# Attention with a sorted mixture of experts: output rows sent tile by tile, the seventh batch's outputs read ahead of a sorted group

**Profiler page.** The page is one execution under the profiler, slowest core; times in us unless marked ns, Lnnn a source line. Parts: engine busy times, 40 slices in busy tenths (PEclk is TensorE's granted clock), DMA queues, the critical chain, the costliest instruction groups (busy, mean ns, idle before and its releaser), DMA issues.

```text
span 782.9 us, 15402 instructions
## 1 busy us (share of the span) xinstructions
PE 747.8 (96%) x5121; PEld 514.4 (66%) x5121; DVE 566.8 (72%) x1972; ACT 535.7 (68%) x1549; POOL 375.8 (48%) x682
## 2 busy tenths in 40 slices
PE   5899999999999999999999999999999999999963
PEld 3566676666666676667666676667666766667652
DVE  3677758887688758875888758875888678838655
ACT  5677757777577757775777757775777678845410
POOL 5477624555254624553454625462455435424664
PEclk9899999999999999999999999999999999999978
DMA  9996000000000000000000000000000352204301
GB/s 303 306 297 191 2 1 1 3 4 12 1 1 1 15 2 1 3 8 8 2 1 1 15 2 1 1 14 1 2 1 8 81 148 49 83 1 116 83 29 34
DMA packets 22654, 35.78 MB, mean 46 GB/s; under 512 B 2457, under 2 KB 13729, under 8 KB 22576
## 3 DMA queue, kind: packets, MB, share of 16 engines
q1 hardware_dynamic: 20816, 31.64, 14.2%
q0 software_dynamic: 1760, 3.17, 1.3%
HBM read 13.94 MB, written 21.31 MB: 45 GB/s over the span
## 4 chain that ended last, share of the span: by engine, by line
PE 88%; DVE 4%; POOL 3%; issue 2%; ACT 1%; DMA 0%; POOLq 0%; SPq 0%; DVEq 0%
PE bank L545 21%; PE bank L552 20%; PE bank L560 19%; PE bank L522 9%; PE bank L524 8%; PE bank L523 8%; POOL out L502 2%; DVE out_sb L1257 1%; PE bank L579 1%; POOL rstd L496 1%; PE bank L778 1%; PE bank L576 1%; DVE bank L1002 1%; PE bank L807 0%; DMA xT<-in_xT 0%
## 5 line engine op out<-in xcount | busy, mean ns | idle before, releaser
L438 POOL TENSOR_SCALAR probs<-probs,rsums 128x512 f32<-128x512 f32 (+3 forms) x512 | 264.3, 531 | 351.0 <-DVE rsums L1008 350.5
L854 ACT ACTIVATE probs<-bank,negmax 128x512 f32<-128x512 f32 (+3 forms) x512 | 266.0, 527 | 65.8 <-DVE negmax L1002 65.3
L1002 DVE CUSTOM_DVE_ANT_0 bank<-bank,mask 128x512 f32<-128x512 f32 (+3 forms) x512 | 243.1, 507 | 88.5 <-PE bank L545 88.4
L552 PE MATMUL bank<-ident,probs 128*128 128x128 f32 x1280 | 179.5, 279 | 1.7 <-POOL probs L438 1.0
L1016 DVE COPY pT<-bank 128x512 f32<-128x512 f32 (+1 forms) x192 | 123.8, 645 | 75.3 <-PE bank L552 75.3
L552 PEld LDWEIGHTS bank<-ident,probs 128*128 128x128 f32 x1280 | 142.2, 141 | 50.3 <-issue 26.0
L560 PE MATMUL bank<-pT,v_sb 128*64 128x512 f32 (+3 forms) x1024 | 152.0, 439 | 0.1
L860 ACT ACTIVATE pT<-bank 128x512 f32<-128x512 f32 (+2 forms) x192 | 94.3, 491 | 75.3 <-PE bank L552 72.3
L560 PEld LDWEIGHTS bank<-pT,v_sb 128*64 128x64 f32 x1024 | 68.1, 137 | 77.2 <-issue 59.2
L545 PE MATMUL bank<-k_hi,q_lo 64*128 64x512 f32 (+3 forms) x512 | 106.4, 412 | 0.8 <-ACT probs L854 0.8
L854 ACT ACTIVATION_READ_ACCUMULATOR probs<-bank,negmax 128x1 f32 x512 | 104.3, 204 | 0.0
(11 more groups left out here) (168 smaller groups left out, 986.1 us busy)
## 6 DMA issues: line engine op xcount, KB each, us to landing
sorted_rows<-fill SPq DMA_DIRECT2D x1, 16770.0 KB, 61.8
w_tile<-in_experts SPq DMA_DIRECT2D x31, 192.5 KB, 2.5
xs<-sorted_rows SPq DMA_DIRECT2D x31, 64.5 KB, 2.0
xT<-in_xT SPq DMA_DIRECT2D x1, 1792.0 KB, 10.3
w_all<-in_experts SPq DMA_DIRECT2D x1, 1540.0 KB, 6.7
wv_raw<-in_wvT SPq DMA_DIRECT2D x1, 512.0 KB, 4.7
wo_raw<-in_wo SPq DMA_DIRECT2D x1, 512.0 KB, 11.4
out<-out_last SPq DMA_DIRECT2D x2, 256.0 KB, 2.3
```

What stands on the lines that cost most here:

```text
L438: pool.tensor_scalar(rows, rows, rsums[:, par, i, h:h + 1], 1.0, ALU.mult, ALU.mult).then_inc(normed, 1)
L552: last = pe.transpose(t_bank[t_no][:, n * P:(n + 1) * P], probs[:, par, h, at:at + P], ident[:, :])
L854: act.activation(probs[:, par, h, rows_of(i)], s_bank[slot][h][:, 0:w], ACT.Exp, scale=-1.0, bias=negmax[:, par, i, h:h + 1], accum_out=su ...
L1002: dve.tensor_tensor_reduce(out=s, in0=s, in1=mask[:, S - w:S], scale=-1.0, scalar=-MASKED, op0=ALU.add, op1=ALU.min, accum_out=negmax[:, p ...
```

**Old kernel.**

| | before |
|---|---|
| median of the runs | 783.75 us |
| the profiled execution, time | 784.79 us |
| its span | 782.9 us |
| granted TensorE clock, mean | 0.985 |
| TensorE matmuls busy | 747.8 us (96%) |
| VectorE busy | 566.8 us (72%) |
| ScalarE busy | 535.7 us (68%) |
| GpSimd busy | 375.8 us (48%) |

**Task.**

```python
def attn(x, w_q, w_k, w_v, w_o):
    q = einsum('ntc,hdc->nhtd', x, w_q); k = ...; v = ...
    a = einsum('nhtd,nhsd->nhts', q, k) * 64 ** -0.5
    a = where(causal, -inf, a)
    y = einsum('nhts,nhsd->nthd', softmax(a), v).reshape(n, t, -1)
    return y @ w_o

def ffn(x, Wg, bg, W1, b1, W2, b2):
    idx = argmax(softmax(x @ Wg + bg))          # one expert for each token
    h = gelu(einsum('th,ehi->tei', x, W1) + b1)
    y = einsum('tei,eih->teh', h, W2) + b2
    return take_along_axis(y, idx)

x = layernorm(x + attn(x, ...))
x = layernorm(x + ffn(x, ...))
```

**Change tried.** The normalised tiles of a group each count `out_ready` up, and each send waits for its own tile. `finish_last(0)` moves ahead of `second_stats(5)`, and TensorE waits for its first step (`last_step` 1) instead of its fourth. `last_rstd(0)` moves ahead of `second_rstd(5)`, and `store_last(0)` from the end of beat 8 to beat 6, ahead of `finish_rows(5)`.

```diff
             def send_out(n):
-                pool.wait_ge(out_ready, n + 1)
                 for k in group_tiles(n):
+                    pool.wait_ge(out_ready, k + 1)
                     pool.indirect_dma_start(out, bass.IndirectOffsetOnAxis(xs[:, k, C:ROW].bitcast(U32), 0),
...
             for n in range(GROUPS):
+                if n == 5:
+                    last_rstd(0)
                 second_rstd(n)
                 send_out(n)
-                if n == 5:
-                    last_rstd(0)
             last_rstd(1)
...
-                    pe.wait_ge(last_step, 4 * last)
+                    pe.wait_ge(last_step, last)
...
             def finish_rows(n):
                 dve.wait_ge(rstd2_ready, n + 1)
                 for k in group_tiles(n):
-                    last = dve.tensor_scalar(out_sb[:, k, :], r2[:, k, :], aggr2[:, k, 0:1], rstd2[:, k:k + 1],
-                                             ALU.subtract, ALU.mult)
-                last.then_inc(out_ready, 1)
+                    dve.tensor_scalar(out_sb[:, k, :], r2[:, k, :], aggr2[:, k, 0:1], rstd2[:, k:k + 1],
+                                      ALU.subtract, ALU.mult).then_inc(out_ready, 1)
...
             for n in range(1, GROUPS + 1):
+                if n == 6:
+                    finish_last(0)
                 second_stats(n - 1)
                 if n == 1:
                     normalise_last(B - 1)
-                if n == 6:
-                    finish_last(0)
                 mask_all(2 * n - 2)
                 mask_all(2 * n - 1)
...
                     add_bias(n + 1)
+                if n == 6:
+                    store_last(0)
                 finish_rows(n - 1)
-                if n == 8:
-                    store_last(0)
             finish_last(1)
             store_last(1)
```

**Estimate beforehand.** The prediction took GpSimd's cycle of one power operation and four sends per sorted group as the bound. Gains 6.0 + 2.0 less costs 0.3 and 0.7 gave 7.0 us saved: 776.8 us, between 774.5 and 780.0 us.

**After the run.** The kernel now needs 0.67% less time.

| | before | after |
|---|---|---|
| median | 783.75 us (781.77 to 784.47, 5 runs) | 778.52 us (777.39 to 778.67, 5 runs) |
| ratio to before | | 0.9933, 95% interval 0.9917 to 0.9949 |
| profiled execution, time | 784.79 us | 778.60 us |
| its span | 782.9 us | 776.1 us |
| granted TensorE clock, mean | 0.985 | 0.988 |

The kernel became 5.2 us faster by the medians, 0.67%. The change acts only behind the first power operation of the sorted groups.

A forecast was written before the change was run, and what follows sets the result against it.

The forecast's parts named there:

- The pace: In the sorted groups, GpSimd's cycle of one power operation, an idle stretch and four sends sets the pace, 8.0 to 8.3 us.
- The first send sooner: In each sorted group, sending after one of four tiles starts about 0.8 us sooner; eight groups give 6.0 us.
- TensorE's release: Ahead of group 5's statistics, TensorE comes up to 11 us earlier; only GpSimd's 1.98 us idle before group 6 counts.
- The half clock: After TensorE's 6.50 us wait, the half clock nearly vanishes; first sixteen matmuls took 3.78 us, a later sixteen 1.95 us.
- The wait at each send: On GpSimd, a wait ahead of each send may add up to 0.05 us, 0.7 us in all.
- the strongest way to slower: Waits stop GpSimd preparing sends under earlier ones: 23 sends pay 0.8 instead of 0.30 us, adding 11.5 us; chance of slower 0.04.
- The seventh batch's outputs ahead of group 5's rows: Four output operations ahead of group 5's rows mostly fit into the wait for its power operation and cost 0.3 us.
- The store's earlier place: At the kernel's end, moving the store earlier changes nothing else.
- two costs of together 1.0 us in the sum: Output operations ahead of group 5's rows, 0.3 us, and waits ahead of sends, 0.7 us, both subtracted from the gain.

**Why the prediction was right, and where its terms were off.**

The prediction said 776.8 us, between 774.5 and 780.0 us, by a gain of 7.0 us. The time was 778.52 us, a gain of 5.2 us, and 777.10 us when the same kernel ran again, a gain of 7.8 us over the kernel before beside it. The main cause is the one it named: GpSimd's serial chain of one power operation and four sends per sorted group sets the end, and the change takes idle time out of that chain. GpSimd's busy time in the tail stayed at 41.3 to 41.5 us, while the tail, from the first group's power operation to the end, went from 72.7 to 64.7 us.

- **The pace.** The prediction held that GpSimd's cycle for a sorted group sets the beat in the tail. It gave the cycle as 8.0 to 8.3 us; the trace of before has it at 7.9 to 8.3 us. With the last send of three groups left out, the tail became 2.9 us shorter, so the sends lie on the path. Three sends are 3.8 us; not all of that came through, because VectorE, with the seventh batch's work before group 5's rows, became the late one: GpSimd waited 1.5 us more for the rows of groups 4 and 5, and smaller differences gave 0.6 us back. The chain sets the end only by a small margin there.
- **The first send sooner.** The prediction took 0.8 us for each group, 6.0 us in all, for sending after one tile instead of four. It measured 5.9 us: the idle time ahead of a group's first send fell by 0.77 us in six groups (from 1.96 to 1.19 us in most of them), by 0.73 us in group 5 and by 0.51 us in the last, which has three tiles. With this half of the change alone the kernel took 780.70 us against 784.45 us and the tail was 4.5 us shorter; the gain of groups 4 and 5 was lost again in 3.38 us of idle time ahead of group 6, where 1.98 us had stood.
- **TensorE's release.** The prediction counted only the 1.98 us that GpSimd idled, although TensorE's wait fell from 6.50 to 0.40 us. It put TensorE up to 11 us earlier; in the tail TensorE reached group 6's second products 9.1 us earlier, and 10.3 us when the same kernel ran again. GpSimd took group 6's variance 6.7 us earlier, so that was enough, with 2.4 us to spare. With the reordering and the release alone the kernel took 782.62 us against 784.45 us and the tail was 1.9 us shorter. The two halves, 4.5 and 1.9 us, leave 1.6 us that only both together give.
- **The half clock, missed in one profile of two.** The prediction said it would nearly vanish with the wait. In the first profile of the kernel after it did not: the sixteen matmuls behind TensorE's release, with a wait of 0.40 us, took 3.38 us, against 3.78 us before and 1.95 us at the full clock. When the same kernel ran again, TensorE waited for nothing there and they took 2.05 us. It reached the end in neither, since group 6's variance was 2.4 us early or more. With TensorE released at the variance again, but the new order kept, that slack was gone and GpSimd idled 0.92 us, although the medians do not separate that kernel from the kernel after.
- **The wait at each send, mis-sized.** The prediction took up to 0.05 us each, 0.7 us in all, from no row (31 waits of 0.05 us would be 1.6 us), and named as the strongest way to slower that the wait would stop GpSimd's queue from preparing a send under the one before it. The sends stayed 1.27 us apart with 0.30 us between them: the term measured nothing. The Trainium skill, in "DMA: Bandwidth & Descriptors" (section "Anatomy of one DMA — SWDGE (gpsimd) path"), states that a semaphore wait happens on the issuing sequencer before dispatch. The trace agrees: GpSimd itself idles 1.19 us ahead of a group's first send, released by VectorE's rows. That a wait already met adds nothing is shown by the 1.27 us alone.
- **The seventh batch's outputs ahead of group 5's rows, mis-sized.** Taken at 0.3 us, they cost 0.04 us: GpSimd waited 1.23 us for that group's first tile, and 1.19 us for that of groups 4, 6 and 7. They fitted almost wholly into the wait for the power operation.
- **The store's earlier place.** "Changes nothing else at the end" held. With the store and its power operation put back the tail was 64.9 us, against 65.2 us for the kernel after beside it.

So two costs of together 1.0 us in the sum were hardly there, and the tail gained 8.0 us rather than 7.0 us. That the medians differ by 5.2 us all the same is not a missing mechanism of the tail. Of the 2.8 us between the two, 1.2 us is the part ahead of the tail, which took 711.44 us against 710.21 us; 0.6 us is time outside the recorded span (2.5 us against 1.9 us); and 1.0 us is that the profiled execution of the kernel before took 784.79 us, above its median of 783.75 us. The part ahead varies by itself: it took 709.73 us in the other profile of the kernel after, and 1.0 of these 1.7 us is present after 34 us. When the kernel after ran again beside new runs of the kernel before, the medians differ by 7.8 us (ratio 0.9908, interval 0.9892 to 0.9923). The size of the gain is thus known only to about 5 to 8 us; the tails of its two profiles, against the one profile of before, give 8.0 and 7.5 us. How near 776.8 us came within that spread is chance. Why the start varies from run to run stays open.

**What to carry to other kernels.**

Look for the engine whose row has no idle time except one that repeats each cycle, even if its busy share is small: here GpSimd was busy for 48% of the span and set the last 70 us, and letting its first transfer start after one tile of four took 0.8 us from every cycle. A wait that ends further up, like TensorE's 6.50 us, is worth only what the engine on the chain idles for it (GpSimd's 1.98 us), but removing it can be what lets another gain through: the two halves of this change, each alone, gave 4.5 and 1.9 us of the tail, and both together 8.0 us. When medians and traces differ by a microsecond or two in a kernel of 780 us, compare the stretch that the change touches, and run the same kernel twice before a mechanism is looked for.

**What the runs showed of the hardware.**

Short waits do not guarantee the full clock. The windows of TensorE in the kernel before show it at 0.50 of full speed behind the idle time of 6.50 us; in the first profile of the kernel after it is 0.83 and 0.74 at the same place, behind idle times of only 0.40 us, at 739.8 and 744.7 us. First before:

```profile
core 0: us, PE busy (x), PEclk, DMA share, GB/s
744.00:748.00 4.00, 0.28 (x3) 1.00 0.04 12
748.00:752.00 4.00, 1.23 (x6) 0.57 0.15 46
752.00:756.00 4.00, 4.00 (x19) 0.50 0.05 16
```

Then after:

```profile
740.00:744.00 4.00, 3.78 (x18) 1.00 0.15 42
744.00:748.00 4.00, 3.60 (x25) 0.83 0.10 33
748.00:752.00 4.00, 4.00 (x18) 0.74 0.10 29
752.00:756.00 4.00, 4.00 (x33) 1.00 0.33 98
```

When the same kernel ran again, and in the kernel with the last send of three groups left out, only the first of the two idle times was there; the sixteen matmuls took 2.05 us and the granted clock was 1.00 in every window from 736 to 760 us, so it did not fall. With the store and its power operation put back both idle times were there again, of 0.40 and 0.41 us, and the sixteen took 3.35 us. Of the clock's two levels, 0.50 is 1.2 GHz and 1.00 is 2.4 GHz, and the shares between are stretches that hold both. The Trainium skill, in "TensorE: Matmul & The Clock Gate" (section "What's actually happening"), states that the throttled state is the default and that activity releases it. By that rule TensorE's long wait explains the 0.50 before, and the trace agrees; what tipped it after waits of 0.40 us stays open.

In three of the eight profiles one power operation takes 1.39 to 1.45 us instead of 1.05 us, and in seven one send takes 1.27 to 1.39 us instead of 0.97 us. The two together add up to about 0.7 us to a tail, and they fall on other groups in other runs.
